# Norm pieces of the local layers reordered, first attention's scores in pairs, token split 2560/1536, on eight cores

**Profile.** The page is one execution under the profiler, slowest core; times in us unless marked ns, Lnnn a source line. Parts: engine busy times, 40 slices in busy tenths (PEclk is TensorE's granted clock), DMA queues, the critical chain, the costliest instruction groups (busy, mean ns, idle before and its releaser), DMA issues. The chain is left out here.

```text
span 3041.0 us, 46901 instructions; the slowest of 8 cores (2988.3 to 3041.0 us)
## 1 busy us (share of the span) xinstructions
PE 2638.7 (87%) x14658; PEld 1192.2 (39%) x14658; DVE 1306.0 (43%) x2333; ACT 1586.5 (52%) x2206; POOL 285.9 (9%) x446
## 2 busy tenths in 40 slices
PE   5989999989999999935577777999998777799996
PEld 2433333333333333311333344555554334455552
DVE  1223332323223222117656656544435665565436
ACT  0167668877789989906255557211111455621124
POOL 2000100010010000013100021001100000200200
PEclk9999999999999999965888888999999988799997
DMA  7143524144143132057300014222221000433402
GB/s 115 23 75 56 106 40 100 32 72 94 26 72 64 20 69 53 9 103 231 76 6 6 8 15 70 32 32 42 35 42 21 12 9 3 84 88 60 77 1 84
DMA packets 119702, 164.57 MB, mean 54 GB/s; under 512 B 11374, under 2 KB 85168, under 8 KB 119332
## 3 DMA queue, kind: packets, MB, share of 16 engines
q0 software_dynamic: 67904, 93.11, 20.5%
q1 hardware_dynamic: 51556, 68.36, 7.5%
HBM read 229.02 MB, written 28.24 MB: 85 GB/s over the span
## 5 line engine op out<-in xcount | busy, mean ns | idle before, releaser
L812 ACT ACTIVATE LA_ex<-psAll 128x768 bf16<-128x768 f32 (+3 forms) x1128 | 932.6, 855 | 205.7 <-PE psAll L728 128.9
L1779 ACT ACTIVATE LF_gl<-psAll,pvc 128x412 bf16<-128x412 f32 (+2 forms) x198 | 118.0, 596 | 597.2 <-PE psAll L1696 597.0
L728 PE MATMUL psAll<-LA_Q,LA_K 64*128 64x384 bf16 (+3 forms) x2256 | 393.7, 345 | 17.6 <-ACT LA_ex L812 9.9
L747 PE MATMUL psAll<-LA_ex,LA_V 128*65 128x384 bf16 (+3 forms) x1128 | 388.3, 344 | 0.1
L751 PE MATMUL psAll<-LA_ex,LA_V 128*128 128x384 bf16 (+3 forms) x1128 | 381.9, 339 | 0.3 <-DVE LA_nb L831 0.2
L1914 DVE SCALAR_TENSOR_TENSOR LF_h<-psAll,pvc,LF_gl 128x412 bf16<-128x412 f32 (+2 forms) x198 | 126.0, 636 | 433.0 <-ACT LF_gl L1779 422.1
L728 PEld LDWEIGHTS psAll<-LA_Q,LA_K 64*128 64x128 bf16 x2256 | 110.3, 93 | 402.2 <-issue 398.3
L1382 ACT ACTIVATE LL_ex<-psAll,bias_l 128x768 bf16<-128x768 f32 (+8 forms) x220 | 171.1, 801 | 121.4 <-PE psAll L1320 116.6
L842 DVE RECIPROCAL LA_rd<-LA_rd 128x384 f32<-128x384 f32 (+2 forms) x48 | 136.1, 2834 | 203.6 <-DMA LA_rd<-denspill 203.5
L1284 PE MATMUL psAll<-LXB,LWA 128*128 128x384 bf16 (+3 forms) x832 | 148.5, 343 | 57.7 <-PEq L921 25.4
L1886 DVE TENSOR_TENSOR LX<-LX,psAll 128x412 f32<-128x412 f32 (+2 forms) x360 | 187.2, 564 | 7.2 <-PE psAll L1675 7.1
(11 more groups left out here) (176 smaller groups left out, 3222.5 us busy)
## 6 DMA issues: line engine op xcount, KB each, us to landing
LWA<-w POOLq DMA_DIRECT2D x54, 256.0 KB, 8.5
LA_W<-wqc POOLq DMA_DIRECT2D x48, 256.0 KB, 4.0
LA_W<-woc POOLq DMA_DIRECT2D x48, 256.0 KB, 4.5
LA_W<-wkc POOLq DMA_DIRECT2D x40, 256.0 KB, 4.4
LF_WB<-w POOLq DMA_DIRECT2D x36, 256.0 KB, 15.3
LL_r<-rspill SPq DMA_DIRECT2D x16, 412.0 KB, 5.2
x0spill<-LX SPq DMA_DIRECT2D x4, 1648.0 KB, 9.3
LF_x_sq<-x0spill SPq DMA_DIRECT2D x32, 193.5 KB, 3.4
```

What stands on the lines that cost most here:

```text
L728: mm = pe.matmul(B.bank(2 * (n % 2) + side)[:, lo:w], K[64 * side:64 * side + 64, hp, kb * 128:(kb + 1) * 128], Q[64 * side:64 * side + 64 ...
L747: pe.matmul(AV[0][0:65, lo:w], V4[:, kb, hp, 0:65], ex[n % NEX][:, 0, lo:w], start=(kb == 0), stop=last)
L812: a.activation(out=ex[n % NEX][:, :, lo:w], in_=B.ps[:, 2 * (n % 2):2 * (n % 2) + 2, lo:w], func=AF.Exp, scale=0.125).then_inc(exp_d, 1)
```

**Starting point.**

| what | value |
|---|---|
| median of 3 runs | 3035.21 us (3032.09 to 3279.03) |
| profiled execution, its own time | 3042.61 us |
| span of its slowest core, core 3 (odd) | 3041.0 us |
| spans of the even cores | 2988.3 to 2993.6 us |
| spans of the odd cores | 3029.4 to 3041.0 us |
| PE, ACT, DVE busy on core 3 | 2638.7, 1586.5, 1306.0 us |
| slices 2 to 17 of 40, PE busy in tenths (first attention, core 3) | mostly 9, clock mostly 9 |
| slices 19 to 24 (layer norm and first local stage) | 3 to 7, clock 5 to 8 |

**Task.**

```python
# x: [4, 4096, 1024] f32; 16 heads of 64, causal
x = layernorm(x + attention(x))                       # W_q, W_k, W_v, W_o: 1024 x 1024
x = layernorm(x + ffn_block(x))                       # seen as 2 sequences of 8192
# ffn_block: two layers; ffn_block(x) is the x after both
for l in range(2):
    h = shift_token(x)
    q, k, v = split(h @ wqkv[l])                      # 8 heads of 64
    q, k = l2norm(q) * q_scale[l], l2norm(k) * k_scale[l]
    q, k = rotary_xpos(q, k)
    x = x + local_attention(q, k, v) @ wo[l]          # this window of 512 and the one before,
                                                      # keys at most 512 back
    h = layernorm(shift_token(x)) * ln_g[l] + ln_b[l]
    a, g = split(h @ w1[l] + b1[l])                   # 2730 each
    x = x + (a * gelu(g)) @ w2[l] + b2[l]
```

**Modification.** The even cores take 2560 tokens instead of 2548, the odd ones 1536 instead of 1548 (on an odd core the second feed-forward stage is cut into 3 tiles of 512 instead of 4 of 387, and the second local stage into 4 tiles of 384 tokens instead of 384, 384, 384, 256 and 140). In the first attention TensorE issues the scores of two slots, then the projection matmuls of both, then the values of both. HOLD goes from 10 to 16 on the odd cores. In the local stages `lead` makes one chain of the halo pieces and the first tile, whose raw results ScalarE copies instead of VectorE; `beside` puts R of both k pieces ahead of the first N, and one more event between some R and its N; most squares are written into the place of the result (K or Q) instead of the one shared buffer; and the rotation tables are scaled just before the first rotation of a tile.

```diff
@@ -13,7 +13,7 @@
 
 D = 1024
 NTOK = 4096
-SPLIT = 2548
+SPLIT = 2560
 NEG = -1.0e9
 IDK = 64
 INNER = 512
@@ -60,7 +60,7 @@
         self.resident = not back
         self.NX, self.NW, self.NB, self.NXR, self.NAB, self.NEX = (
             (1, 5, 1, 3, 11, 5) if back else (1, 24, 2, 3, 11, 5))
-        self.HOLD, self.DIVAT, self.INVAT = (10, 7.0, 6) if back else (8, 7.0, 5)
+        self.HOLD, self.DIVAT, self.INVAT = (16, 7.0, 6) if back else (8, 7.0, 5)
         self.rows = [even_tiles(self.base[l], self.T[l], 512) for l in range(2)]
         self.RW = max(w for r in self.rows for _, w in r)
         self.LB = [local_tiles(self.T[l]) for l in range(2)]
@@ -782,12 +782,13 @@
                     if j == 7:
                         mm.then_inc(f_done, 1)
 
-                for s in range(P.NSLOT + 1):
-                    if s < P.NS:
-                        scores(s)
-                    for n, j in P.matmuls.get(s, []):
+                for s in range(0, P.NSLOT + 1, 2):
+                    for n in (s, s + 1):
+                        if n < P.NS:
+                            scores(n)
+                    for n, j in P.matmuls.get(s, []) + P.matmuls.get(s + 1, []):
                         group_matmul(n, j)
-                    for n in P.values.get(s, []):
+                    for n in P.values.get(s, []) + P.values.get(s + 1, []):
                         values(n)
 
             @block.scalar
@@ -1054,30 +1055,32 @@
         blocks = list(range(b0, b0 + nb))
         return [("V", p, tuple(blocks[i:i + 2])) for i in range(0, nb, 2)]
 
-    def first(p):
-
-        un = [(kq, j) for kq in (("k",) if p < 0 else ("k", "q")) for j in range(2)]
-        vb = values(p)
-        out = [("R", p) + un[0]]
-        for i in range(len(un)):
-            out.append(("R", p) + un[i + 1] if i + 1 < len(un) else vb.pop(0))
-            out.append(("N", p) + un[i])
-            if len(vb) > 1 and i == len(un) - 2:
+    def lead():
+
+        ps = list(range(-nh, 1))
+        un = [(p, kq, j) for p in ps for kq in (("k",) if p < 0 else ("k", "q")) for j in range(2)]
+        vb = [v for p in ps for v in values(p)]
+        out = [("R",) + un[0]]
+        for i, u in enumerate(un):
+            if i + 1 < len(un):
+                out.append(("R",) + un[i + 1])
+            else:
                 out.append(vb.pop(0))
-            out.append(("T", p) + un[i])
-        return out
+            out.append(("N",) + u)
+            if i >= len(un) - len(vb) - 1 and vb[1:]:
+                out.append(vb.pop(0))
+            out.append(("T",) + u)
+        return out + vb
 
     def beside(p):
 
         k0, k1, q0, q1 = ("k", 0), ("k", 1), ("q", 0), ("q", 1)
         v0, v1 = (values(p) + [None])[:2]
-        return [("R", p) + k0, ("N", p) + k0, ("R", p) + k1, ("T", p) + k0, ("N", p) + k1,
-                ("R", p) + q0, ("T", p) + k1, ("N", p) + q0, ("R", p) + q1, ("T", p) + q0,
-                v0, ("N", p) + q1, v1, ("T", p) + q1]
-
-    ev = []
-    for p in range(-nh, 1):
-        ev += first(p)
+        return [("R", p) + k0, ("R", p) + k1, ("N", p) + k0, ("T", p) + k0, ("R", p) + q0,
+                ("N", p) + k1, ("T", p) + k1, v0, ("N", p) + q0, ("R", p) + q1, ("T", p) + q0,
+                v1, ("N", p) + q1, ("T", p) + q1]
+
+    ev = lead()
     groups = [tile_groups(R, l, t) for t in range(NLQ)]
     units = [(t, hp, g) for t in range(NLQ) for hp in range(4) for g in groups[t]]
     begin = [units.index((t, 0, groups[t][0])) for t in range(NLQ)] + [len(units)]
...
@@ -1219,6 +1228,22 @@
             s = PLACE[ev] % 3
             return B.ps[:, 2 * s:2 * s + 2, 0:w]
 
+        def result(p, kq, j, w):
+            if kq == "q":
+                return Qr[:, 2 * j:2 * j + 2, 0:w]
+            m0 = blocks(p)[0] % NKR
+            return Kr[:, 2 * j:2 * j + 2, m0 * 128:m0 * 128 + w]
+
+        def squares(p, kq, j, w):
+            return result(p, kq, j, w) if in_place(p, kq) else sqb[:, :, 0:w]
+
+        def wait_raw(eng, k):
+
+            if k < NLEAD:
+                eng.wait_ge(rawl, k + 1)
+            else:
+                eng.wait_ge(rawd, k + 1 - NLEAD)
+
         def release(eng, ev):
 
             i = PLACE[ev]
...
@@ -1290,14 +1315,14 @@
                         r0, w = tile(p)
                         pe.wait_ge(sqd, k + 1)
                         for i in range(2):
-                            mm = pe.matmul(B.bank(s2 + i)[:, 0:w], B.hs2, sqb[:, i, 0:w],
+                            mm = pe.matmul(B.bank(s2 + i)[:, 0:w], B.hs2, squares(p, kq, j, w)[:, i, :],
                                            start=True, stop=True)
                         mm.then_inc(u_done, 1)
                     elif ev[0] == "T":
                         p, kq, j = ev[1:]
...
@@ -1362,7 +1387,13 @@
             def _(a):
                 for ev in EV:
                     k = NUM[ev]
-                    if ev[0] == "N":
+                    if ev[0] == "R" and k < NLEAD:
+                        r0, w = tile(ev[1])
+                        a.wait_ge(u_done, PLACE[ev] + 1)
+                        if k >= 2:
+                            a.wait_ge(outd, k - 1)
+                        a.copy(out=raw[k % 2][:, :, 0:w], in_=pset(ev, w)).then_inc(rawl, 1)
+                    elif ev[0] == "N":
                         p, kq, j = ev[1:]
                         r0, w = tile(p)
                         a.wait_ge(u_done, PLACE[ev] + 1)
@@ -1397,40 +1428,34 @@
 
             @block.vector
             def _(v):
-                seen = -NH - 1
                 v.memset(Vr[:, :, :, 64:128], 1.0).then_inc(one_d, 1)
                 for ev in EV:
                     k = NUM[ev]
                     if ev[0] == "R":
                         p, kq, j = ev[1:]
                         r0, w = tile(p)
-                        if p != seen:
-                            seen = p
+                        if k >= NLEAD:
+                            v.wait_ge(u_done, PLACE[ev] + 1)
+                            v.wait_ge(outd, k - 1)
+                            v.tensor_copy(out=raw[k % 2][:, :, 0:w], in_=pset(ev, w)).then_inc(rawd, 1)
+                        wait_raw(v, k)
+                        if ("N", p, kq, j) in NSQB[1:]:
+                            v.wait_ge(u_done, PLACE[NSQB[NSQB.index(("N", p, kq, j)) - 1]] + 1)
+                        v.tensor_mul(out=squares(p, kq, j, w), in0=raw[k % 2][:, :, 0:w],
+                                     in1=raw[k % 2][:, :, 0:w]).then_inc(sqd, 1)
+                    elif ev[0] == "T":
+                        p, kq, j = ev[1:]
+                        r0, w = tile(p)
+                        ct = tab[:, 0:1, 0:w] if kq == "k" else tab[:, 2:3, 0:w]
+                        st = tab[:, 1:2, 0:w] if kq == "k" else tab[:, 3:4, 0:w]
+                        dst = result(p, kq, j, w)
+                        if (kq, j) == ("k", 0):
                             wt = tile(p)[1]
                             v.wait_ge(tab_ld, 16 * (p + NH + 1))
                             v.tensor_scalar_mul(out=tab[:, 0, 0:wt], in0=tab[:, 0, 0:wt],
                                                 scalar1=B.pcol(l, PV_KS)).then_inc(tab_q, 1)
                             v.tensor_scalar_mul(out=tab[:, 2, 0:wt], in0=tab[:, 2, 0:wt],
                                                 scalar1=B.pcol(l, PV_QS)).then_inc(tab_q, 1)
-                        v.wait_ge(u_done, PLACE[ev] + 1)
-                        if k >= 2:
-                            v.wait_ge(outd, k - 1)
-                        v.tensor_copy(out=raw[k % 2][:, :, 0:w], in_=pset(ev, w)).then_inc(rawd, 1)
-                        v.wait_ge(rawd, k + 1)
-                        if k > 0:
-                            v.wait_ge(u_done, PLACE[NEV[k - 1]] + 1)
-                        v.tensor_mul(out=sqb[:, :, 0:w], in0=raw[k % 2][:, :, 0:w],
-                                     in1=raw[k % 2][:, :, 0:w]).then_inc(sqd, 1)
-                    elif ev[0] == "T":
-                        p, kq, j = ev[1:]
-                        r0, w = tile(p)
-                        ct = tab[:, 0:1, 0:w] if kq == "k" else tab[:, 2:3, 0:w]
-                        st = tab[:, 1:2, 0:w] if kq == "k" else tab[:, 3:4, 0:w]
-                        if kq == "k":
-                            m0 = blocks(p)[0] % NKR
-                            dst = Kr[:, 2 * j:2 * j + 2, m0 * 128:m0 * 128 + w]
-                        else:
-                            dst = Qr[:, 2 * j:2 * j + 2, 0:w]
                         v.wait_ge(u_done, PLACE[ev] + 1)
                         v.wait_ge(tab_q, 2 * (p + NH + 1))
                         if k > 0:
```

More of the change, by code:

```diff
@@ L1150, in stage_local @@
     rawd = B.sem(f"lo{l}_raw")
+    rawl = B.sem(f"lo{l}_raw_lead")
     sqd = B.sem(f"lo{l}_sq")
@@ L1181, in stage_local, with in_place @@
             BYPLACE.append(ev)
-    NEV = [ev for ev in EV if ev[0] == "N"]
+    def in_place(p, kq):
+        return kq == "k" or p <= 0
```

(6 more changed lines are left out.)

**Estimate beforehand.** Both roles bound the time, TensorE pacing most of the first attention. Odd: 3041 - 58 - 12 - 30 - 5 = 2936; even: 2989 - 20 - 30 + 8 = 2947, less 6 from profile to median: 2941 us, range 2905 to 2985.

**Outcome.** Change in run time: -4.7%.

The changed kernel takes 2894.74 us (median of 4 runs) against 3038.7 us before (4 runs): the ratio is 0.953, with a 95% interval of 0.9503 to 0.9558, so it is 144 us faster. In some executions of a kernel one die shows a lower clock and takes longer (3171.89 us here, 3279.03 before, 3010.58 with the old local order put back, 3163.88 and 3244.75 of the four with the old split put back); these count in no ratio and no stage time. The profiled execution's span is 2893.6 us, and both roles now end together: even cores at 2878.3 to 2893.6 us, odd ones at 2881.6 to 2889.8.

A forecast was written before the change was run, and what follows sets the result against it.

The forecast's parts named there:

- Local stages: Local stages: new order puts work between R and N, cutting TensorE's 42 us wait for squares; 30 us off either role.
- Pairs of scores: First attention: paired scores save 0.1 us per slot without a diagonal block; 58 us off odd cores, 20 off even.
- The strongest counter-case of the prediction: First attention: ScalarE idles while TensorE stands behind a pair's second score; tail and extra tokens eat the rest; about 3038 us.
- Later output projections: First attention, odd cores: starting the output projections later takes some 12 us of waits off.
- The split: Token split: 12 columns and one local tile fewer, against a longer tail; odd cores gain about 5 us, even lose 8.

**Why the prediction was right or wrong.**

The main cause of the measured 144 us, the largest single part of it, is the order of the norm pieces (R projects q or k, N sums its squares, T rotates it) that stand beside the scores in the local stages. With that order alone the kernel before went from 3043.84 to 2995.15 us, and with it taken back alone the changed one went from 2894.74 to 2981.2 us; the even cores' two local stages were 36 and 35 us shorter in the first case and 43 and 40 us longer in the second, of a total of 56 and 57 us. The rest came from the later scaling of the rotation tables, the later output projections and the split; the pairs of scores gave nothing. The prediction, 2941 us with a range of 2905 to 2985, had the direction right and lay outside on the fast side.

**Local stages, forecast 30 us for both together on either role: this is the step that failed.** The even cores gained 113 us in them, the odd ones 96, of which 17 belong to the split. The prediction took the wait of N's matmuls for squares, 42 us on the odd core, as all that the order could touch, and supposed that a part would only move. Three things were left out. First, ScalarE's logarithm for an N placed right behind a rotation waited for that rotation to finish on VectorE, since there is one buffer for its result, and the exponentials queued behind it: 23.5 us in one local stage of core 4 before, 10.0 with the new order alone, 2.2 in the changed kernel. Running half of the new order in each local stage showed two parts of about equal size: moving one R ahead of the first N gave 22 us a stage, keeping N away from the rotations gave 23, both together 36. Second, VectorE waited 12.3 us a stage for the DMA of the rotation tables ahead of the raw copy that TensorE was waiting for; moving the scaling alone gave 12 to 14 us a stage on the even cores. The Trainium skill says in "Perfetto Trace Analysis", under "Tensor Engine Instruction (MATMUL, LD_WEIGHTS)", that ScalarE and VectorE are strict first-in, first-out; the trace agrees: at the start of a tile the copy's input was ready, and VectorE stood 1.88 us for the DMA and then did two scalings before it. Third, with fewer gaps the granted clock was higher: 0.86 before and 0.93 after in local stage 0 of core 4, in which the same matmuls were busy for 265.9 us instead of 289.4. That is 23.5 of the 57 us of the stage, and no row of waits shows it. (The changed kernel also has 12 tokens more there.) What squares in place and ScalarE's copies in the lead bring is small: with the old order kept, a kernel with them and the later table scaling was 1 to 3 us a stage faster on the even cores than one with the later scaling alone.

**Pairs of scores, forecast 58 us on the odd cores and 20 on the even ones: they gave nothing.** With the scores one slot at a time again the changed kernel took 2891.48 us, and the odd cores' attention 1181.5 us against 1180.9. The prediction reckoned 0.1 us of TensorE time for each of 960 slots, 96 us at most, and took 60 percent of it. TensorE did save time: up to the last scores of core 3 it was busy for 1090 us with scores one slot at a time and for 1033 in pairs, 57 us less. The Trainium skill says in "TensorEngine Tiling (Array Packing)", under "Key Properties", that changing the tiling mode drains TensorE; the trace agrees, with about 0.1 us on either side of a group of scores (0.26 us from the scores to the next full matmul before, 0.16 of them for 384 columns at 2.4 GHz). But the second score of a pair waits for the exponential two units back, and TensorE stands in order: those waits grew from 7.8 to 51.2 us on core 3. In the dense stretch from 325 to 435 us, 102 exponentials fit where 96 did; from 1150 to 1260, where ScalarE sets the pace, 140 where 152 did. The strongest counter-case of the prediction named this mechanism; the error was to weigh it at 40 percent of the saving where it took all. That the 58 us taken are close to TensorE's 57 is chance, since the 58 stood for time off the kernel. On the even cores the attention became 6 us longer with the pairs.

**Later output projections, forecast 12 us: about 25.** The start of the odd cores' last scores moved from 1139 to 1111 us after the first. It stayed at 1112.5 with the pairs undone and at 1114 with the split undone, so what is left, the start at slot 16 instead of 10, did it, by exclusion; it was not run alone. The wait of the output projections for the divided heads fell from 18.7 us before to 2.8 us in the run without pairs. The step was named rightly and mis-sized by half.

**The split, forecast 5 us off the odd cores and 8 onto the even ones: 36 off and none on.** With 2548 tokens put back the odd cores ended 36 us later on the mean and the even ones no earlier. The prediction counted 12 columns and one local tile and set a longer tail of 512-row tiles against them; the tile was priced too low, and that the feed-forward cut gains was not seen. The second local stage has 4 full tiles instead of 3 full and 2 small ones and is 17 us shorter (244.3 to 227.4), and the second feed-forward stage, with 3 tiles of 512 instead of 4 of 387, is 11 us shorter (434.4 to 423.2): on core 3 it has 560 fewer matmuls and 15 us less TensorE time, of which about 7 are fewer columns and matmuls and the rest a slightly higher clock. Its longer tail did not show in the sum. The changed kernel's even cores end at 2884 us on the mean and its odd ones at 2886; without the split the odd cores set the time, 2927.37 us.

**The sum.** Odd: 35 us from the attention, 96 from the local stages, 17 from the feed-forward stages, which is 148 of the 149 by which their mean end moved (3035.1 to 2885.8). Even: 113 from the local stages, 2 from feed-forward, and 9 given back in the attention, 106 of 106. On the odd cores 36 of the 149 us are the split's, spread over these stages. Without them the local stages gave 79 us there and 113 on the even cores, where 30 were forecast: underrated by 49 and 83. The other misses on the odd cores nearly cancelled, by chance: 58 us too much for the pairs, 13 too little for the output projections, 31 too little for the split.

Left open: why the two halves of the local order overlap (22 and 23 make 36). The order alone (36 and 35 us) and the later table scaling alone (12 and 14) add up to 48 and 49 of the 56 and 57 us of the even cores' local stages, and to 35 of the 46 of the odd cores' first one; whether squares in place and ScalarE's copies bring the rest once the order is new was not run. A second buffer for the logarithm's result, which would test ScalarE's wait by itself, was not tried, nor was the later start of the output projections alone.

**What to carry to other kernels.**

Where several engines work through one list in order, price a new order not by the wait of one line but by every place where an instruction stands at the head of its queue with its input not ready, on the helping engines as well: here the wait that one would price, TensorE's at N, showed 31 us in a stage of an even core, and the change gave 57. Put at least one other piece of work between a producer and its consumer, and a wait for a DMA behind the work that doesn't need it. When TensorE saves time in a loop that it shares with ScalarE, look at the stretches in which ScalarE is the slower one before counting the saving; and when a tile cut can be moved by a few rows, price the tiles that go, not only the columns: 12 columns fewer were worth 36 us.

**What the runs showed of the hardware.**

In the local stages of this kernel TensorE's granted clock rose as its idle time fell. In local stage 0 of core 4 the idle time was 97.2 us and the mean granted clock 0.86 before; 92.0 us and 0.88 with only the table scaling moved; 80.4 us and 0.91 with only the new order; 63.6 us and 0.93 in the changed kernel (the two levels are 1.2 and 2.4 GHz). That added 23.5 us to the 33.6 of idle time saved. The mean duration of a matmul of R went from 381 to 328 ns: 116 of the 448 lasted over 500 ns before and 21 in the changed kernel; most of the others lasted about 326.

A matmul has a small fixed share beside its columns: at the full clock one of 387 columns took 165 ns from start to start and one of 512 took 216, which is 4 and 3 ns above the 161 and 213 ns of their columns at 2.4 GHz. In the second feed-forward stage of an odd core 560 matmuls fewer are worth about 4 us by this, 12 columns fewer about 3 us.
